# Gated experts: slot lists inverted with bfloat16 one-hot rows of eight groups at a time on three engines, and token rows in DRAM numbered partition by partition

**Profiler page.** How to read it: one execution, slowest core, us unless ns; L and a number is a source line. 1 busy time by engine, 2 the same in 40 slices (tenths; PEclk the granted TensorE clock), 3 DMA queues, 4 the chain that set the end, 5 groups by cost and what they waited for, 6 DMA issues and landing times. The chain is left out here.

```text
span 1153.8 us, 20788 instructions
## 1 busy us (share of the span) xinstructions
PE 921.3 (80%) x6537; PEld 722.6 (63%) x6538; DVE 752.6 (65%) x1830; ACT 600.1 (52%) x1416; POOL 297.4 (26%) x300
## 2 busy tenths in 40 slices
PE   3499999965365879999970579898989677999998
PEld 3377877844253868878860356666666445777775
DVE  3465766696656844444437658686869756889887
ACT  0044344344424034444434657676767566888885
POOL 1497200043100657777753010202000000000000
PEclk8899999978576579999995679999999788999999
DMA  9704200000002011111125384544530005365430
GB/s 385 294 7 141 75 0 1 1 1 0 1 1 73 1 33 52 51 52 50 50 45 143 80 195 113 119 127 100 145 74 1 2 16 135 102 113 105 91 82 18
DMA packets 48547, 88.70 MB, mean 77 GB/s; under 512 B 6082, under 2 KB 19922, under 8 KB 47208
## 3 DMA queue, kind: packets, MB, share of 16 engines
q1 hardware_dynamic: 43880, 78.52, 25.1%
q0 software_dynamic: 4608, 9.45, 3.0%
HBM read 70.51 MB, written 17.43 MB: 76 GB/s over the span
## 5 line engine op out<-in xcount | busy, mean ns | idle before, releaser
L2173 ACT ACTIVATE f_prob<-psum,f_neg_max 128x128 f32<-128x128 f32 (+7 forms) x128 | 95.2, 744 | 42.5 <-DVE f_neg_max L2108 41.3
L2108 DVE TENSOR_REDUCE f_neg_max<-psum 128x1 f32<-128x128 f32 (+7 forms) x128 | 95.7, 749 | 28.4 <-PE psum L2017 27.4
L1726 ACT ACTIVATE e_hid<-psum,f_b 128x512 f32<-128x512 f32 x128 | 87.5, 690 | 31.5 <-PE psum L90 29.6
L1798 DVE TENSOR_TENSOR e_weighted_lo<-e_weighted,e_weighted_hi 128x512 fp32r<-128x512 f32 x128 | 88.4, 691 | 23.5 <-ACT e_weighted_hi L1732 17.5
L1015 PE MATMUL psum<-ident,y 128*128 128x128 f32 x128 | 33.7, 415 | 83.2 <-ACT y L975 82.5
L2031 PE MATMUL psum<-ident,f_prob 128*128 128x128 f32 x576 | 88.4, 281 | 11.0 <-DVE f_probT L2114 5.6
L1794 DVE TENSOR_TENSOR e_weighted<-e_hid,e_gate_all 128x512 f32<-128x512 f32 x128 | 87.4, 684 | 10.9 <-DMA e_gate_all<-gate_rows 10.9
L1526 DVE TENSOR_TENSOR e_hid<-e_gate,psum 128x342 f32<-128x342 f32 x72 | 36.8, 511 | 80.1 <-ACT e_gate L1480 78.5
L1732 ACT CAST e_weighted_hi<-e_weighted 128x512 fp32r<-128x512 f32 x128 | 78.3, 612 | 9.2 <-DVE e_weighted L1794 9.2
L1015 PEld LDWEIGHTS psum<-ident,y 128*128 128x128 f32 x128 | 22.4, 210 | 94.8 <-ACT y L975 93.9
L1387 POOL DMA_INDIRECT y_rows<-e_y_out,e_scatter_to x72 | 71.0, 987 | 28.9 <-issue 19.8
(11 more groups left out here) (408 smaller groups left out, 2418.7 us busy)
## 6 DMA issues: line engine op xcount, KB each, us to landing
e_gate_all<-gate_rows SPq DMA_DIRECT2D x16, 1024.0 KB, 11.3
conv_xs<-in_x_rows SPq DMA_DIRECT2D x8, 1152.0 KB, 20.3
qk_parts<-y SPq DMA_DIRECT2D x32, 256.0 KB, 3.9
f_q<-qk_parts SPq DMA_DIRECT2D x32, 256.0 KB, 5.0
f_k<-qk_parts SPq DMA_DIRECT2D x20, 256.0 KB, 7.5
conv_taps<-in_taps SPq DMA_DIRECT2D x8, 512.0 KB, 20.6
y<-qk_parts SPq DMA_DIRECT2D x12, 256.0 KB, 5.2
b_stage<-in_w SPq DMA_DIRECT2D x4, 684.0 KB, 4.0
```

Source lines behind the costliest of these rows:

```text
L1726: s.activation(hid[n % HID][:], ps[:, n % 4], ACT.Gelu, bias=k.f1_b[:, n:n + 1]).then_inc(hid_taken, 1)
L1798: v.tensor_tensor(w_lo[n % RING], weighted[n % RING][:], w_hi[n % RING].bitcast(F32), ALU.subtract).then_inc(lo_ready, 1)
L2108: v.tensor_reduce(neg_max[:, n:n + 1], sc(n), AX.X, ALU.max, negate=True).then_inc(max_ready, 1)
L2173: s.activation(prob[n % 4][:, 0:(n // HEADS + 1) * P], sc(n), ACT.Exp, bias=neg_max[:, n:n + 1], accum_out=total[:, n:n + 1]).then_inc(pro ...
```

**Starting point.**

| | us |
|---|---|
| median of 3 runs | 1159.5 (1158.3 to 1160.1) |
| the profiled execution | 1155.5 |
| its span, first to last instruction | 1153.8 |
| its mean granted TensorE clock | 0.893 of full speed |

**Reference program.**

```python
def _L2_ffn_ref(x, router_w, w1, w2, w3):
    flat = x.reshape(-1, C)                       # 4096 tokens, C = 128
    probs = jax.nn.softmax(flat @ router_w.T, axis=-1)
    topk_probs, topk_idx = jax.lax.top_k(probs, 2)          # 2 of 8 experts
    topk_probs = topk_probs / (jnp.sum(topk_probs, axis=-1, keepdims=True) + 1e-09)
    onehot = jax.nn.one_hot(topk_idx, 8, dtype=flat.dtype)
    gates = jnp.einsum('nk,nke->ne', topk_probs, onehot)
    h = silu(jnp.einsum('nc,ehc->neh', flat, w1)) * jnp.einsum('nc,ehc->neh', flat, w3)
    y = jnp.einsum('neh,ech->nec', h, w2)
    return jnp.einsum('ne,nec->nc', gates, y)
```

**Patch.** The pair's number is split in two. VectorE makes plain one-hot rows of blocks and of lanes, bfloat16 and for eight groups in one instruction each; GpSimd multiplies the block rows by the group's number, ScalarE by the partition's number, and TensorE's one bfloat16 product for each group (144 columns) sums both. VectorE puts the pair's number together from the two sums, in ten steps instead of six. x_rows and y_rows are numbered so that the 32 tokens of one partition lie together in DRAM; the store of x_rows, the loads of y_rows and the indices follow this.

```diff
-            steps, numbers, slot_no = sbo("steps", [P, MOST]), sbo("numbers", [P, P]), sbo("slot_no", [P, SLOTS])
-            first_slot = sbo("first_slot", [P, SLOTS])
-            pair_no = sbo("pair_no", [P, GROUPS])
+            steps, numbers, slot_no = sbo("steps", [P, MOST]), sbo("numbers", [P, P], BF16), sbo("slot_no", [P, SLOTS])
+            first_slot, part_no = sbo("first_slot", [P, SLOTS], BF16), sbo("part_no", [P, 1])
+
+            group_no = sbo("group_no", [P, GROUPS], BF16)
...
-            lane, block_of = sbo("lane", [P, GROUPS]), sbo("block_of", [P, GROUPS])
-            BATCH, DVE_BLOCKS, LANES = 4, 2, 4
-            lane_hot = [sbo(f"lane_hot{i}", [P, P]) for i in range(LANES)]
-            block_hot = [sbo(f"block_hot{i}", [P, BATCH, SLOTS]) for i in range(2)]
+            lane, block_of = sbo("lane", [P, GROUPS], BF16), sbo("block_of", [P, GROUPS], BF16)
+            BATCH = 8
+            lane_hot = [sbo(f"lane_hot{i}", [P, BATCH, P], BF16) for i in range(2)]
+            block_hot = [sbo(f"block_hot{i}", [P, BATCH, SLOTS], BF16) for i in range(2)]
+            numbered = [sbo(f"numbered{i}", [P, BATCH, 2, SLOTS], BF16) for i in range(2)]
...
-            RANK, COUNT, TOTAL, LIST = ps[:, 0], ps[0:GROUPS, 1, 0:E], ps[:, 2, 0:E], ps[:, 3, 0:SLOTS]
+            RANK, COUNT, TOTAL, LIST = ps[:, 0], ps[0:GROUPS, 1, 0:E], ps[:, 2, 0:E], ps[:, 3, 0:2 * SLOTS]
...
-                    sp.dma_start(x_rows.rearrange("(t p) c -> p t c", p=P), xh).then_inc(x_stored, 16)
+                    sp.dma_start(x_rows.rearrange("(p t) c -> p t c", p=P), xh).then_inc(x_stored, 16)
...
-                    g.iota(pair_no[:], [[P, GROUPS]], base=P, channel_multiplier=1, **loose).then_inc(consts, 1)
-                    pool.wait_ge(consts, 8)
+                    g.iota(group_no[:], [[2 * TILES, 2], [1, TILES]], base=1, channel_multiplier=0, **loose).then_inc(consts, 1)
+                    g.iota(part_no[:], [[1, 1]], base=0, channel_multiplier=1, **loose).then_inc(consts, 1)
...
-                    pool.wait_ge(step, STEPS)
                     for n in range(GROUPS // BATCH):
+                        pool.wait_ge(hot, 2 * n + 1)
                         if n >= 2:
                             pool.wait_ge(hot_used, (n - 1) * BATCH)
-                        for i in range(DVE_BLOCKS, BATCH):
-                            at = n * BATCH + i
-                            g.tensor_scalar(block_hot[n % 2][:, i], first_slot[:], block_of[:, at:at + 1],
-                                            pair_no[:, at:at + 1], ALU.is_equal, ALU.mult).then_inc(pool_hot, 1)
+                        g.tensor_tensor(numbered[n % 2][:, :, 0], block_hot[n % 2][:],
+                                        group_no[:, n * BATCH:n * BATCH + BATCH].unsqueeze(2).to_broadcast([P, BATCH, SLOTS]),
+                                        ALU.mult).then_inc(by_group, 1)
...
                     for g in range(GROUPS):
                         n, j = divmod(g, BATCH)
-                        pe.wait_ge(hot, n * (BATCH + DVE_BLOCKS) + DVE_BLOCKS + j + 1)
-                        if j >= DVE_BLOCKS:
-                            pe.wait_ge(pool_hot, n * (BATCH - DVE_BLOCKS) + j - DVE_BLOCKS + 1)
-                        t.matmul(LIST, lane_hot[g % LANES][:], block_hot[n % 2][:, j], start=(g == 0),
-                                 stop=(g == GROUPS - 1)).then_inc(hot_used, 1)
+                        if j == 0:
+                            pe.wait_ge(hot, 2 * n + 2)
+                            pe.wait_ge(by_group, n + 1)
+                            pe.wait_ge(by_part, n + 1)
+                        t.matmul(LIST, lane_hot[n % 2][:, j], numbered[n % 2][:, j].rearrange("p w s -> p (w s)"),
+                                 start=(g == 0), stop=(g == GROUPS - 1)).then_inc(hot_used, 1)
 
                 @block.scalar
                 def _(act):
                     r.scalar(act)
+                    act.wait_ge(consts, 11)
+                    for n in range(GROUPS // BATCH):
+                        act.wait_ge(hot, 2 * n + 1)
+                        if n >= 2:
+                            act.wait_ge(hot_used, (n - 1) * BATCH)
+                        nc.scalar.activation(numbered[n % 2][:, :, 1], block_hot[n % 2][:], ACT.Copy,
+                                             scale=part_no[:, 0:1]).then_inc(by_part, 1)
...
-                    for g in range(GROUPS):
-                        n, j = divmod(g, BATCH)
-                        if j == 0:
-                            if n >= 2:
-                                dve.wait_ge(hot_used, (n - 1) * BATCH)
-                            for i in range(DVE_BLOCKS):
-                                v.tensor_scalar(block_hot[n % 2][:, i], first_slot[:], block_of[:, g + i:g + i + 1],
-                                                pair_no[:, g + i:g + i + 1], ALU.is_equal, ALU.mult).then_inc(hot, 1)
-                        if g >= LANES:
-                            dve.wait_ge(hot_used, g - LANES + 1)
-                        v.tensor_scalar(lane_hot[g % LANES][:], numbers[:], lane[:, g:g + 1], None, ALU.is_equal).then_inc(hot, 1)
+                    for n in range(GROUPS // BATCH):
+                        some = slice(n * BATCH, n * BATCH + BATCH)
+                        if n >= 2:
+                            dve.wait_ge(hot_used, (n - 1) * BATCH)
+                        v.tensor_tensor(block_hot[n % 2][:], first_slot[:].unsqueeze(1).to_broadcast([P, BATCH, SLOTS]),
+                                        block_of[:, some].unsqueeze(2).to_broadcast([P, BATCH, SLOTS]),
+                                        ALU.is_equal).then_inc(hot, 1)
+                        v.tensor_tensor(lane_hot[n % 2][:], numbers[:].unsqueeze(1).to_broadcast([P, BATCH, P]),
+                                        lane[:, some].unsqueeze(2).to_broadcast([P, BATCH, P]),
+                                        ALU.is_equal).then_inc(hot, 1)
 
                     done(v.tensor_tensor(passed[:], first_slot[0:1].unsqueeze(2).to_broadcast([1, SLOTS, E]),
                                          starts[0:1].unsqueeze(1).to_broadcast([1, SLOTS, E]), ALU.is_ge))
@@ -1337,11 +1346,18 @@
                     done(v.tensor_scalar(expert_of[:], block_expert[:], -1.0, None, ALU.add))
 
                     dve.wait_ge(hot_used, GROUPS)
-                    done(v.tensor_scalar(empty[:], LIST, 0.0, None, ALU.is_equal))
-                    done(v.tensor_scalar(pair[:], LIST, float(P), 0.0, ALU.subtract, ALU.max))
-                    done(v.tensor_scalar(second[:], pair[:], float(B * N), float(B * N), ALU.is_ge, ALU.mult))
-                    done(v.tensor_tensor(gather_from[:], pair[:], second[:], ALU.subtract))
-                    done(v.tensor_tensor(empty[:], empty[:], slot_no[:], ALU.mult))
+                    BY_GROUP, BY_PART = LIST[:, 0:SLOTS], LIST[:, SLOTS:]
+                    v.tensor_scalar(empty[:], BY_GROUP, 0.0, None, ALU.is_equal).then_inc(step, 1)
+                    v.tensor_scalar(second[:], BY_GROUP, 2.0 * TILES, None, ALU.is_ge).then_inc(step, 1)
+                    count += 2
+                    done(v.tensor_scalar(pair[:], BY_PART, float(TILES), -1.0, ALU.mult, ALU.add))
+                    done(v.tensor_tensor(pair[:], BY_GROUP, pair[:], ALU.add))
+                    done(v.scalar_tensor_tensor(pair[:], second[:], -2.0 * TILES, pair[:], ALU.mult, ALU.add))
+                    done(v.tensor_scalar(pair[:], pair[:], 0.0, None, ALU.max))
+                    v.tensor_copy(gather_from[:], pair[:]).then_inc(step, 1)
+                    v.tensor_tensor(empty[:], empty[:], slot_no[:], ALU.mult).then_inc(step, 1)
+                    count += 2
+                    done(v.scalar_tensor_tensor(pair[:], second[:], float(B * N), pair[:], ALU.mult, ALU.add))
                     done(v.tensor_tensor(scatter_to[:], pair[:], empty[:], ALU.add))
...
-                pairs = y_rows[0:PAIRS].rearrange("(q t p) c -> p q t c", q=2, p=P)
+                pairs = y_rows[0:PAIRS].rearrange("(q p t) c -> p q t c", q=2, p=P)
```

More of the change, by code:

```diff
@@ L1209, in swiglu_experts @@
             spread, ranked, totalled, step = sem("spread"), sem("ranked"), sem("totalled"), sem("step")
-            hot, pool_hot, hot_used = sem("hot"), sem("pool_hot"), sem("hot_used")
-            RANK, COUNT, TOTAL, LIST = ps[:, 0], ps[0:GROUPS, 1, 0:E], ps[:, 2, 0:E], ps[:, 3, 0:SLOTS]
+            hot, by_group, by_part, hot_used = sem("hot"), sem("by_group"), sem("by_part"), sem("hot_used")
+            RANK, COUNT, TOTAL, LIST = ps[:, 0], ps[0:GROUPS, 1, 0:E], ps[:, 2, 0:E], ps[:, 3, 0:2 * SLOTS]
             STEPS = 12
@@ L1229, in _ @@
                     g.iota(first_slot[:], [[P, SLOTS]], base=0, channel_multiplier=0, **loose).then_inc(consts, 1)
-                    g.iota(pair_no[:], [[P, GROUPS]], base=P, channel_multiplier=1, **loose).then_inc(consts, 1)
-                    pool.wait_ge(consts, 8)
```

(7 more changed lines are left out.)

**Estimate beforehand.** The prediction took the serial list inversion as bound by VectorE and GpSimd in turn, 15.7 + 11.2 = 26.9 us before its end. About +1 us for the list and -0.5 us for the load gave 1160.0 us, range 1150.5 to 1163.0.

**After the run.** Run time stayed within half a per cent, down by 0.41%.

The kernel takes 1153.8 us with the change (median of 5 runs, 1152.1 to 1154.0) against 1159.5 us before, 5.7 us less by the medians. The ratio over all runs is 0.9959, 95% interval 0.9946 to 0.9971, or 4.8 us (3.4 to 6.3 us) of 1159.5 us gained. The profiled execution took 1154.0 us, its span is 1152.3 us. The two spans differ by only 1.5 us, since the profiled execution of before (1155.5 us) was 4.0 us faster than the median of its kernel; so the stages are compared, not the spans.

A forecast was written before the change was run, and what follows sets the result against it.

The forecast's parts named there:

- TensorE set the old pace and is off the limit: Slot-list inversion: float32 products, 27.6 us for 128 passes, paced it; one bfloat16 product per group takes about 1.7 us for eight.
- VectorE and GpSimd take turns: Slot-list inversion: GpSimd's two-input multiply and VectorE's operations run one after the other, as in the old tail; so no gain.
- The price of a turn: Inversion, per batch of eight groups: VectorE 0.74 + 1.22 us, GpSimd's multiply of 576 elements about 1.4 us.
- The sum: Inversion, eight batches: VectorE's 15.7 us plus GpSimd's 11.2 us, 26.9 us if they run one after the other.
- The end of the list: Behind the inversion's batches: last eight products, about 1.5 us, plus the expert list's two-input comparison of 576 elements, 0.7 us.
- Four more steps: Behind the list: four further VectorE steps add 0.8 us at 233 ns each, less where two need no wait.
- The y rows: Kernel tail: y rows in 4 KB pieces arrive earlier, but serial VectorE and GpSimd operations fill it; gain 0.3 to 1 us.
- The faster side: Inversion: the two engines overlap, list done in 18 us, kernel about 1150 us; chance of faster 0.34.

**Why the prediction missed.**

The kernel became 5.7 us faster (1153.8 against 1159.5 us, 3.4 to 6.3 us by the interval) where 0.5 us slower, thus no change, was held likeliest. The main cause of the gain is the inversion of the slot lists: with the new list alone the kernel took 1150.9 us against 1157.2 us before on the same chip, with the new row numbers alone 1157.2 us against 1157.2 us. Paced by TensorE's float32 passes, eight groups took 3.41 us before; paced by VectorE and GpSimd in turn, they take 2.755 us now, and the list is read after 23.81 us instead of 28.75 us.

- **TensorE set the old pace and is off the limit: right.** In the old inversion its passes followed one another without a gap, eight in the 1.707 us of four groups, while VectorE was busy 16.9 of 20 us. Its products went from 128 passes in 27.6 us to 64 in 8.9 us, 1.1 us for eight where 1.7 us was forecast. TensorE now waits.
- **VectorE and GpSimd take turns: right.** It was read from the old kernel's tail, where a GpSimd add of 2.34 us took 4.16 us beside VectorE. In the new inversion GpSimd's multiply was recorded at 2.06 us; with a wait that keeps it apart from VectorE it took 1.15 us, and VectorE's block rows fell from 1.58 to 0.75 us. The Trainium skill (SBUF — State Buffer, section "SBUF: two separate sides") calls the port pair that VectorE's operations on two SBUF tensors share with GpSimd "an exclusive lock, not a bandwidth split". The trace agrees: VectorE's 1.70 us for block rows behind a multiply is its own 0.75 us and 0.95 us of waiting, and its lane rows, beside which a multiply waited, took 1.21 us, as long as without one (1.22 us).
- **The price of a turn: the step that failed.** The sum took 1.96 us of VectorE and 1.4 us of GpSimd for a batch of eight groups, 3.36 us, or 26.9 us for eight batches. Measured are 2.755 us and 22.0 us. GpSimd's part was scaled from a float32 row of 512 elements (1271 ns) to 1.4 us for 576; the bfloat16 multiply took 1.15 us alone. With VectorE's share at 1.80 us, by the starts of the same two operations in the kernel in which VectorE does the multiply too, 0.955 us of each period is left as GpSimd's turn, as also in the 0.95 us that VectorE waited; the rest of its record seems to pass while VectorE still runs. That is 0.45 us for a batch, 3.6 us for eight. VectorE's two operations start 0.67 and 1.13 us apart where their records of 0.74 and 1.22 us had been added: 0.16 us for a batch, 1.3 us for eight. The two make 4.9 us of the 5.3 us by which the list was ready earlier than forecast (23.8 against 29.1 us).
- **The end of the list: close, in another way.** The forecast had 1.5 us of products and 0.7 us of the expert list behind the last turn, for 29.1 us in all. The comparison of the expert list took the eighth turn beside GpSimd, and the list was read 1.8 us after the eight periods (23.81 - 22.04): products and expert list ran side by side.
- **Four more steps: +0.8 us forecast, +0.55 us measured.** Steps without a wait in between start 0.11 to 0.15 us apart.
- **The y rows: a gain of 0.3 to 1 us forecast, none measured.** They came faster, mostly at 400 to 430 GB/s instead of 290 GB/s, but VectorE and GpSimd, taking turns, filled the tail as the prediction said. Only the gain it still gave them failed: GpSimd's last add ended 21.7 us behind the first load with the new numbers alone and 21.5 us before, and the next layer began 3.48 us behind it in both; from the first load to the next layer it took 25.2 us with the new numbers, 25.0 us without.
- **The faster side, about 1150 us if the engines overlapped: not what happened.** They did not overlap; the turns were cheaper. That the measured 1153.8 us lies on this side is no credit to it, as it came by another mechanism.

What stays open: in the profiled execution of the change the expert stage took 1.1 us longer (193.8 us; 192.5 to 193.8 us over six traces). That goes with the granted clock, which rose to full 10.5 us behind the first gather instead of 7.9 us. Whether the change has a part in it is not shown: the same list with the old row numbers had the rise after 8.7 us, the one with VectorE multiplying after 7.7 us.

**What to carry to other kernels.**

Where GpSimd and VectorE both read two tensors from SBUF, as in this inversion (1.80 + 0.955 = 2.755 us), add their times up rather than take the larger, but take each price from a row of its own data type, and the step between starts rather than the length of the record. A record in such a stretch can hold the wait for the other engine (2.06 us here for a multiply of 1.15 us): before believing that an operation is slow, run it once with nothing beside it. And then ask whether the slower engine should have the work at all: 576 elements cost GpSimd a turn of 0.955 us and VectorE 0.67 us, and with VectorE doing both the list took 21.55 us instead of 23.81 us.

**What the runs showed of the hardware.**

With TensorE recorded busy for 19.4 of 20 us in the old inversion, the granted clock stood at 0.50 throughout (1.2 GHz), as it did in the new one with 6.7 us of 20. In the expert stage it rose to full (2.4 GHz) 7.9 and 8.0 us behind the first gather in the two traces with the old inversion, 7.7 to 10.5 us in the four with the new one, so these runs do not show whether the old inversion's work mattered for it. What a late rise costs they do show: with the rise after 7.7 us the first scatter came 11.0 us behind the first gather, with the rise after 10.5 us 12.4 us. GpSimd's add at the tail waited as long as VectorE ran its operations on two tensors without a pause (9.5 us for two adds of 2.34 us), while in the inversion the two engines alternated at every batch.
